# Expert weights in the matmuls' layout from DRAM instead of turned on the chip, in a fused attention and mixture-of-experts kernel

## The chip, the cores and the metric

One core of a Trainium2 chip runs the whole kernel in one launch. The metric is device time in microseconds (us); lower is better. What the host does to the inputs before the launch is not in it.

## The reference, cut to what matters

```python
xn = _layernorm(x)                                   # x: [1, 2048, 128]
# attention: 16 heads of 8; q, k, v scaled by cos(phase) * amplitude
scores = einsum('bhid,bhjd->bhij', q, k) / sqrt(8)
scores = scores * cos(2 pi (i - j) / S)
w = softmax(scores);  w = (w + roll(w, 1, axis=-1)) / sqrt(2)
attn = (w @ v) @ Wo
# mixture of experts: E = 8 experts, 2 for each token, F = 352
logits = ...                                         # from xn @ wqkv.T, per token and expert
top_logits, idx = top_k(logits, 2);  scores = softmax(top_logits)
for e in range(8):
    a, g = split(x_rep @ w1[e].T, 2)                 # w1: [8, 704, 128]
    he = silu(a) * g @ w2[e].T                       # w2: [8, 128, 352]
    out += where(expert_ids == e, he, 0)
combined = (out * scores).reshape(N, 2, 128).sum(axis=1)
return x + attn + combined
```

## The kernel before

Each engine has a program of its own, and semaphores order them. After the layer norm, the projections and the routing logits, the rest of the kernel is one long loop of **rounds** (`rounds()`), which TensorE (PE), ScalarE (ACT), VectorE (DVE) and SyncE (SP) all walk in step. There are 1024 attention score tiles (16 heads of 64, each 128 x 512) and five of them in a round, so 205 rounds; a head lasts 12.8. In a round PE makes five score tiles in a ring of five PSUM banks (L1292, in a group of three and one of two), ACT takes the exponential of each group (L665), and PE multiplies four earlier tiles at a time (a quad, L1309) with the head's values. Everything else is laid into the rounds by number:

- Round 11: ranks for the routing (`rank_tokens`), then `assign_slots` on DVE, which gives every token and choice a row in `slots_x`. GpSimd (POOL) waits for it and scatters the normalised rows with 32 indirect DMAs (L564) into tiles of 128 rows that belong to one expert. When they have landed it clears `qe` (L571).
- Rounds 12 to 15: bounds of the second half of the heads and their order (`order_rest`, which ends in `order_ready` 2).
- Rounds 16 to 27: `turn_weights`. SP has fetched all of w1 and w2 in their own layout ahead of the rounds, with 7 DMAs (L459, L461) into `store`. In each round PE transposes two of 24 blocks (L1179, L1181) into the PSUM bank `SIDE_BANK`, and DVE copies them into `w1T` and `w2T` (L916, L918, L919).
- From round `EXPERTS_AT` = 29: 39 expert tiles, two in seven rounds (`expert_step`). Of a tile, PE turns the rows (L1218) in its step 0, multiplies by w1 (`widen`, L1228) in steps 1 and 2, and by w2 (`result`, L1237) in the next tile's step 0. `turn_rows` waits for the rows (`xg_ld`); `widen` waits for that tile's weights (`staged_ld`). All stand in PE's one program, between the score tiles and the quads of the round.
- SP copies each tile's weights from `w1T` and `w2T` to one of four places in `store` (`stage_weights`, L433, L434), with the expert's number read from `expert_of`, three tiles ahead. The first two row pairs (`load_rows`, which waits for all 32 scatters) and the first three tiles' weights are asked for in round 28. In round 29 SP waits for the cleared `qe` and loads the operands of two heads into it.
- Heads 3 to 12 also carry 128 **maximum jobs** (`max_job`, L1326, reduced on DVE, L984), some 13 a head. They end in round 166; the expert tiles end in round 165.
- POOL gathers the results, one indirect DMA (L550) a quad, from quad `GATHER_AT` = 209 on.

Of the kernel before, what the change touches and what calls it, by code (L numbers as in the profile page):

```python
# [37 lines left out]
P = 128  # L38
S = 2048
# [40 lines left out]
SECOND_AT = 12  # L80
WEIGHTS_AT = 16
EXPERTS_AT = 29
ROUNDS_A_PAIR = 7
SQUARES_AT = (4, 5)
HALF_HEADS = H // 2
EARLY = HALF_HEADS - EXACT
GATHER_AT = 209
ISQ8 = float(1.0 / np.sqrt(D))
# [12 lines left out]
MOST = 1e33  # L101
ONES = 4
STAGES = 4
# [5 lines left out]
def build(nc, x, Wq, Wk, Wv, Wo, phase, amp, wqkv, w1, w2, ident_in, desc_in, cs_in, sel_in, tri_in, below_in, count_in, heads_in, earlier_in, out):  # L109
# [11 lines left out]
    with ExitStack() as ctx:  # L121
# [15 lines left out]
        parts_f32 = store[:].bitcast(F32)  # L137
        w1raw = parts_f32[:, 0:E * 2 * NF * DM].rearrange("p (b e h) -> p b e h", b=2 * NF, h=DM)
        w2raw = parts_f32[:, E * 2 * NF * DM:E * (2 * NF * DM + F)].rearrange("p (e f) -> p e f", f=F)
        gathered = parts_f32[:, 3 * S:5 * S].rearrange("p (r t d) -> p r t d", r=2, d=DM)  # L140
# [60 lines left out]
        slot = sb("slot", [P, 2, NT], mybir.dt.uint32)  # L201
        w1T = sb("w1T", [P, E, 2 * F], F32)
        over_w1 = w1T[:].rearrange("p e f -> p (e f)")
        rotated = whole_rotated[0:2] + [over_w1[:, S * i:S * i + S] for i in range(2)]
        squares = [rotated[i][:, 0:S // 2].bitcast(BF16) for i in range(4)]
        w2T = sb("w2T", [P, E, NF, DM], F32)
        xgT = sb("xgT", [P, 2, P], F32)
# [10 lines left out]
        rden = sb("rden", [P, 4, NC, 1], F32)  # L218
        whole_q = w1T[:].rearrange("p e f -> p (e f)")[0:1 + ROWS, 0:S]
        whole_k = w1T[:].rearrange("p e f -> p (e f)")[0:1 + ROWS, S:2 * S]  # L220
        whole_mx = sb("whole_mx", [P, NT], F32)
# [8 lines left out]
        ident_ld, const_ld, wmat_ld, phase_ld, cs_ld = (sem(n) for n in ("ident_ld", "const_ld", "wmat_ld", "phase_ld", "cs_ld"))  # L230
        w_ld, route_ld, head_ld = sem("w_ld"), sem("route_ld"), sem("head_ld")
        dve_step, var_ready, sd_ready, xn_ready = (sem(n) for n in ("dve_step", "var_ready", "sd_ready", "xn_ready"))
# [13 lines left out]
        sums_kept, fine_ready, fine_ps, again_ready = (sem(n) for n in ("sums_kept", "fine_ready", "fine_ps", "again_ready"))  # L246
        tr_ready, wT_ready = sem("tr_ready"), sem("wT_ready")
        xg_ld, y_wr = ([sem(f"{n}{half}") for half in range(2)] for n in ("xg_ld", "y_wr"))
# [70 lines left out]
        def expert_step(r):  # L319
# [3 lines left out]
            return (m, step) if 0 <= m <= TILES and at < 6 else (None, None)  # L323

        def weight_blocks(r):

            i = 2 * (r - WEIGHTS_AT)
            return (i, i + 1) if 0 <= i < E * NF else ()

# [39 lines left out]
        def _(sp):  # L369
# [55 lines left out]
            def stage_weights(m):  # L425

                if m == 0:
                    sp.wait_ge(owner_ready, 1)
                    sp.wait_ge(wT_ready, E * NF)
                after(sp, y_ready, m - STAGES + 1)  # L430
                e = sp.value_load(expert_of[0:1, m:m + 1], min_val=0, max_val=E - 1)
                k = m % STAGES
                sp.dma_start(w1_of[k], w1T[:, bass.ds(e, 1), :].rearrange("p o f -> p (o f)")).then_inc(staged_ld[k], 16)  # L433
                sp.dma_start(w2_of[k], w2T[:, bass.ds(e, 1), :, :].rearrange("p o f h -> p (o f) h")).then_inc(staged_ld[k], 16)  # L434

# [17 lines left out]

            sp.wait_ge(scratch_wr, 16 * 16)
            sp.wait_ge(norm_parts, 4)
            sp.wait_ge(v_ready, 4)
            for b in range(2):
                for f, (f0, rows) in enumerate(FCH):
                    sp.dma_start(w1raw[0:rows, NF * b + f, :, :],  # L459
                                 w1[:, F * b + f0:F * b + f0 + rows, :].rearrange("e p h -> p e h")).then_inc(w_ld, 16)  # L460
            sp.dma_start(w2raw, w2.rearrange("e p f -> p e f")).then_inc(w_ld, 16)  # L461

            for r, _, _ in rounds():
                m, step = expert_step(r)
                for p in range(2, PLAIN):
                    issued = groups_for(PER_HEAD * (p - 1))
                    if r == -(-issued // 2):
                        sp.wait_ge(score_ready, issued)
                        load_head(p)
                if r == SECOND_AT + 3:  # L470
                    store_shifts(1)
                if r == WEIGHTS_AT + E * NF // 2:
                    load_rows(0)
                    load_rows(1)
                    for first in range(STAGES - 1):
                        stage_weights(first)
                if r == EXPERTS_AT:
                    sp.wait_ge(rows_ready, 2)
                    sp.wait_ge(order_ready, 2)
                    for i in range(EXACT):  # L480
                        h = sp.value_load(head_order[0:1, PLAIN + i:PLAIN + i + 1], min_val=0, max_val=H - 1)
                        for half in range(2):
                            load_operands(sp, h, qe[:, i, :], ka[:, 2 + i, :], half, exact_ld)
                if step == 1 and m + STAGES - 1 < TILES:
                    stage_weights(m + STAGES - 1)
                if step == 1 and m % 2 == 1 and m // 2 + 2 < ROW_PAIRS:
                    load_rows(m // 2 + 2)
                if step == 1 and m % 2 == 0 and m >= 2:
                    store_results(m // 2 - 1)
                if step == 1 and m == TILES:  # L490
                    store_results(ROW_PAIRS - 1)
# [34 lines left out]
        def _(pool):  # L526
# [4 lines left out]
            nc.gpsimd.memset(ones[:], 1.0).then_inc(ones_ready, 1)  # L531
            nc.gpsimd.memset(w2T[:, :, NF - 1, :], 0.0).then_inc(ones_ready, 1)

# [39 lines left out]
            for w in range(2 * QUADS, H * QUADS):  # L573
                if w % QUADS == 0 and w // QUADS + 1 < H:
                    pool.wait_ge(pv_done, w)
                    head_values(w // QUADS + 1)
                j = w - GATHER_AT
                if j == 0:
                    for half in range(2):
                        pool.wait_ge(y_wr[half], ROW_PAIRS // 2 * 16)  # L580
                    pool.wait_ge(wT_ready, E * NF)
                if 0 <= j < 2 * NT:
                    pool.wait_ge(pv_done, w)
                    gather_result(j)
# [115 lines left out]
        def _(dve):  # L700
# [209 lines left out]

            def take_weights(i):

                dve.wait_ge(tr_ready, i + 1)
                e, b, bank = i // NF, i % NF, SIDE_BANK
                if b < 2:
                    nc.vector.tensor_copy(w1T[:, e, F * b:F * b + F], ps[:, bank, 0:F]).then_inc(wT_ready, 1)  # L916
                else:
                    nc.vector.tensor_copy(w2T[:, e, 0:2, :], ps[:, bank, 0:2 * DM].rearrange("p (c h) -> p c h", h=DM))  # L918
                    nc.vector.tensor_copy(w2T[0:96, e, 2, :], ps[0:96, bank, 2 * DM:3 * DM]).then_inc(wT_ready, 1)  # L919

            def rows_out(m):
# [71 lines left out]
            for r, jobs, quads in rounds():  # L993
# [10 lines left out]
                if r == SECOND_AT + 3:  # L1004
                    order_rest()
                for i in weight_blocks(r):
                    take_weights(i)
                if step == 0:
# [81 lines left out]
        def _(pe):  # L1090
# [77 lines left out]

            def turn_weights(i):

                e, b, bank = i // NF, i % NF, SIDE_BANK
                if i == 0:
                    pe.wait_ge(w_ld, 7 * 16)
                    pe.wait_ge(order_ready, 2)
                    pe.wait_ge(slot_ready, 1)
                after(pe, wT_ready, i)
                for f, (f0, n) in enumerate(FCH):
                    if b < 2:
                        ins = nc.tensor.transpose(ps[:, bank, f0:f0 + n], w1raw[0:n, NF * b + f, e, :], ident[0:n, 0:n])  # L1179
                    else:  # L1180
                        ins = nc.tensor.transpose(ps[0:n, bank, DM * f:DM * f + DM], w2raw[:, e, f0:f0 + n], ident[:])  # L1181
                ins.then_inc(tr_ready, 1)

            pe.wait_ge(wmat_ld, 4 * 16)
# [26 lines left out]
            def turn_rows(m):  # L1211
# [3 lines left out]
                if m == 0:  # L1215
                    pe.wait_ge(wT_ready, E * NF)
                after(pe, hidT_ready, m)
# [127 lines left out]
            for r, jobs, quads in rounds():  # L1345
# [18 lines left out]
                if r == SECOND_AT + 3:  # L1364
                    turn_peaks(1)
                for i in weight_blocks(r)[0:1]:
                    turn_weights(i)
                expert_work(r)
                for w in quads:
                    weighted_values(w)  # L1370
                    between(w)
                for i in weight_blocks(r)[1:2]:
                    turn_weights(i)
            turn_out(H - 1)
# [80 lines left out]
```

## Time and profile before

| | us |
|---|---|
| median of three runs | 688.54 |
| lowest, highest | 687.61, 947.86 |
| span of the profiled execution | 724.2 |
| mean granted TensorE clock in it | 0.951 |

The span goes from the first to the last instruction. The profiled execution has no other time on record, so its span stands for its own time; it is 35.7 us above the median. The page gives busy shares of 85% for PE, 73% for ACT, 35% for DVE and 11% for POOL. A releaser that the profile can't find is called "remote", and in the chain "another core or an unknown queue".

### The profile page before, as it was taken

The page shows a single profiled execution, that of the slowest core. Times are in us where ns is not written, and L with a number is a line of the kernel's source. Part 1 is how long each engine was busy: PE and PEld are TensorE (multiplying, and loading weights), DVE is VectorE, ACT ScalarE, POOL GpSimd, SP SyncE. Part 2 cuts the span into 40 slices and gives each one's busy share as a digit, 9 for nine tenths or more (in the row PEclk, how much of TensorE's full clock was granted, in tenths as well). Part 3 has the DMA queues.
Part 4 walks back from the last instruction along what each step waited for, and adds up shares of the span by engine and source line. Part 5 has one row for each costly group of instructions (what it writes and reads, how often), then busy time and mean ns, then how long its engine had stood idle before and what let it go on. Part 6 is the DMA issues. An engine that isn't in the chain of part 4 may idle for free.

```text
span 724.2 us, 11825 instructions
## 1 busy us (share of the span) xinstructions
PE 616.4 (85%) x4317; PEld 221.3 (31%) x4317; DVE 257.0 (35%) x587; ACT 526.8 (73%) x489; POOL 82.3 (11%) x95
## 2 busy tenths in 40 slices
PE   3868661499999999999999999999899999888885
PEld 1322110133333333333333333334333333212213
DVE  6662700244124334342434334343424343000042
ACT  2658930278887878777786878778787877999992
POOL 4100077300000000000000000000000000445300
PEclk9978955599999999999999999999999999999999
DMA  8335921002441321212222122223132200111002
GB/s 244 110 118 175 247 77 53 14 1 79 169 138 39 101 85 58 93 62 87 69 82 76 60 89 71 85 72 110 38 111 71 79 8 12 28 30 37 25 1 62
DMA packets 49581, 57.33 MB, mean 79 GB/s; under 512 B 7356, under 2 KB 39126, under 8 KB 49266
## 3 DMA queue, kind: packets, MB, share of 16 engines
q1 hardware_dynamic: 46384, 52.04, 22.7%
q0 software_dynamic: 2048, 4.20, 1.9%
q8 instruction: 37, 0.61, 0.3%
q10 hardware_dynamic: 1090, 0.30, 0.2%
q14 instruction: 22, 0.18, 0.1%
HBM read 21.14 MB, written 13.63 MB: 48 GB/s over the span
## 4 chain that ended last, share of the span: by engine, by line
PE 61%; ACT 13%; issue 12%; DVE 6%; another core or an unknown queue 4%; DMA 1%; ACTq 1%; SPq 0%; DVEq 0%
PE ps L1309 25%; PE ps L1292 12%; ACT big L665 11%; PE ps L1228 7%; PE ps L1237 5%; PE ps L1326 4%; DVE m L984 4%; PE ps L1112 1%; PE ps L1316 1%; PE ps L1179 1%; ACT cs L657 1%; ACTq L591 1%; PE ps L1218 1%; PE ps L1267 1%
## 5 line engine op out<-in xcount | busy, mean ns | idle before, releaser
L665 ACT ACTIVATE big<-ps 128x1536 f32<-128x1536 f32 (+1 forms) x410 | 483.2, 1244 | 149.9 <-PE ps L1292 120.9
L1309 PE MATMUL ps<-big,vh 128*32 128x512 f32 x2048 | 268.5, 614 | 0.0
L1292 PE MATMUL ps<-qa,ka 49*128 49x512 f16 x896 | 161.0, 390 | 54.3 <-ACT big L665 27.6
L984 DVE TENSOR_REDUCE m<-ps 128x1 f32<-128x512 f32 x128 | 88.5, 692 | 125.7 <-PE ps L1326 125.7
L1292 PEld LDWEIGHTS ps<-qa,ka 49*128 49x128 f16 x896 | 38.7, 94 | 208.9 <-ACT big L665 154.3
L1228 PE MATMUL ps<-xgT,store 128*128 128x128 f32 (+1 forms) x468 | 72.5, 292 | 0.0
L1309 PEld LDWEIGHTS ps<-big,vh 128*32 128x32 f32 x2048 | 45.8, 110 | 71.7 <-issue 56.6
L1228 PEld LDWEIGHTS ps<-xgT,store 128*128 128x128 f32 (+1 forms) x468 | 55.8, 182 | 25.5 <-issue 25.5
L546 POOL COPY vh<-vaug 128x144 f32 x16 | 5.1, 320 | 503.8 <-PE ps L1309 481.1
L1326 PE MATMUL ps<-ka,attnT 49*128 49x512 f16 x128 | 48.5, 379 | 15.3 <-DVE m L984 15.2
L931 DVE SCALAR_TENSOR_TENSOR cs<-cs,ps 128x384 f32<-128x384 f32 x39 | 21.6, 555 | 59.2 <-ACT cs L657 59.2
L564 POOL DMA_INDIRECT slots_x<-attnT,slot x32 | 31.1, 973 | 53.4 <-DVE slot L901 44.1
L1237 PE MATMUL ps<-store,cs 128*128 128x128 f32 (+1 forms) x234 | 36.5, 292 | 0.0
L967 DVE COPY osb<-ps 128x512 f32<-128x512 f32 x16 | 11.0, 686 | 66.7 <-PE ps L1309 66.7
L550 POOL DMA_INDIRECT store<-slots_y,slot x32 | 30.5, 953 | 30.2 <-PE ps L1309 26.0
L1237 PEld LDWEIGHTS ps<-store,cs 128*128 128x128 f32 (+1 forms) x234 | 29.1, 191 | 12.5 <-issue 12.5
L1326 PEld LDWEIGHTS ps<-ka,attnT 49*128 49x128 f16 x128 | 11.9, 93 | 64.5 <-issue 61.6
L1292 PE MATMUL ps<-attnT,ka 49*128 49x512 f16 x128 | 24.5, 384 | 7.9 <-ACT big L665 6.6
L940 DVE SCALAR_TENSOR_TENSOR cs<-cs,ps 128x384 f32<-128x384 f32 x39 | 21.6, 555 | 25.6 <-PE ps L1228 25.2
L924 DVE COPY xgT<-ps 128x128 f32<-128x128 f32 x39 | 11.4, 292 | 44.3 <-PE ps L1218 44.3
L657 ACT ACTIVATE cs<-ps 128x384 f32<-128x384 f32 x39 | 19.0, 487 | 5.2 <-PE ps L1228 5.2
L1112 PE MATMUL ps<-xnT,wmat 128*64 128x512 f32 x64 | 18.6, 678 | 0.0
(172 smaller groups left out, 270.3 us busy)
## 6 DMA issues: line engine op xcount, KB each, us to landing
store<-w1T SPq DMA_DIRECT2D x39, 352.0 KB, 2.5
store<-w2T SPq DMA_DIRECT2D x39, 192.0 KB, 2.6
qk_parts<-store SPq DMA_DIRECT2D x16, 256.0 KB
qa<-qk_parts SPq DMA_DIRECT2D x27, 128.0 KB
slots_x<-vh SPq DMA_DIRECT2D x5, 512.0 KB, 6.5
cs<-slots_x SPq DMA_DIRECT2D x20, 128.0 KB, 2.5
slots_y<-y SPq DMA_DIRECT2D x19, 128.0 KB, 2.4
store<-in_L_ffn_w SPq DMA_DIRECT2D x4, 512.0 KB, 6.5
```

The costliest lines, as they stand in the source:

```text
L550: nc.gpsimd.indirect_dma_start(gathered[:, r, t, :], None, slots_y, bass.IndirectOffsetOnAxis(ap=slot[:, r, t:t + 1], axis=0)).then_inc(ga ...
L564: nc.gpsimd.indirect_dma_start(slots_x, bass.IndirectOffsetOnAxis(ap=slot[:, r, t:t + 1], axis=0), xn[:, t, :], None).then_inc(scattered, 16)
L657: nc.scalar.activation(turned_gate[:, m % 2, :], ps[:, SIDE_BANK, 0:FP], ACT.Tanh, scale=0.5).then_inc(gate_ready, 1)
L665: nc.scalar.activation(probs[:, prob_of(tiles[0]):prob_of(tiles[-1]) + 1, :], ps[:, bank_of(tiles[0]):bank_of(tiles[-1]) + 1, :], ACT.Exp, ...
L931: nc.vector.scalar_tensor_tensor(turned_gate[:, k, :], turned_gate[:, k, :], 1.0, ps[:, SIDE_BANK, 0:FP], ALU.add, ALU.mult).then_inc(a_ta ...
L984: nc.vector.tensor_reduce(m4[:, NT * r + i, c:c + 1], ps[:, O_BANKS[(p - 1) % 2], :], AX, ALU.max).then_inc(m_reduced, 1)
L1112: ins = nc.tensor.matmul(ps[64 * half:64 * half + 64, PROJ_BANKS[n % 4], :], wmat[:, which, 64 * g:64 * g + 64], xnT[:, CW * c:CW * c + CW ...
L1228: ins = nc.tensor.matmul(ps[0:n, SIDE_BANK, P * f:P * f + P], w1_of[m % STAGES][:, F * b + f0:F * b + f0 + n], xgT[:, m % 2, :], start=Tru ...
L1237: ins = nc.tensor.matmul(ps[:, SIDE_BANK, FP:FP + DM], hidT[0:n, m % 2, f, :], w2_of[m % STAGES][0:n, f, :], start=f == 0, stop=f == NF - 1)
L1292: ins = nc.tensor.matmul(ps[:, bank_of(n), :], k[at:at + KQ, P * o:P * o + P], q[at:at + KQ, CW * c:CW * c + CW], start=True, stop=True, t ...
L1309: ins = nc.tensor.matmul(ps[32 * c:32 * c + 32, O_BANKS[p % 2], :], vh[:, p % 2, o + 8 * b, :], probs[:, prob_of(n), :], start=k == 0, sto ...
L1326: nc.tensor.matmul(ps[:, O_BANKS[(p - 1) % 2], :], qe[at:at + KQ, r, P * i:P * i + P], ka[at:at + KQ, 2 + r, CW * (c % 2):CW * (c % 2) + C ...
```

## The change

The host transposes w1 to [8, 128, 704], and pads, splits and transposes w2 to [8, 128, 3, 128]. `stage_weights` takes a tile's weights from these arrays in DRAM rather than from `w1T` and `w2T`. The loads of w1 and w2 into `store`, `turn_weights`, `take_weights`, both buffers and POOL's clearing of a part of `w2T` are gone. What else lived in `w1T` has a buffer of its own, `second`. `EXPERTS_AT` goes from 29 to 19, and the round in which SP asks for the first rows and weights from 28 to 17; `GATHER_AT` goes from 209 to 201. The waits for the turned weights become waits for `order_ready` and `slot_ready` on PE (in `turn_rows(0)`), and for `scratch_wr`, `norm_parts` and `v_ready` on SP.

```diff
-WEIGHTS_AT = 16
-EXPERTS_AT = 29
+EXPERTS_AT = 19
-GATHER_AT = 209
+GATHER_AT = 201
...
-        w1T = sb("w1T", [P, E, 2 * F], F32)
-        rotated = whole_rotated[0:2] + [over_w1[:, S * i:S * i + S] for i in range(2)]
+        second = sb("second", [P, 2, S], F32)
+        rotated = whole_rotated[0:2] + [second[:, i, :] for i in range(2)]
-        w2T = sb("w2T", [P, E, NF, DM], F32)
...
                 if m == 0:
                     sp.wait_ge(owner_ready, 1)
-                    sp.wait_ge(wT_ready, E * NF)
+                    sp.wait_ge(scratch_wr, 16 * 16)
+                    sp.wait_ge(norm_parts, 4)
+                    sp.wait_ge(v_ready, 4)
                 after(sp, y_ready, m - STAGES + 1)
                 e = sp.value_load(expert_of[0:1, m:m + 1], min_val=0, max_val=E - 1)
                 k = m % STAGES
-                sp.dma_start(w1_of[k], w1T[:, bass.ds(e, 1), :].rearrange("p o f -> p (o f)")).then_inc(staged_ld[k], 16)
-                sp.dma_start(w2_of[k], w2T[:, bass.ds(e, 1), :, :].rearrange("p o f h -> p (o f) h")).then_inc(staged_ld[k], 16)
+                sp.dma_start(w1_of[k], w1[bass.ds(e, 1), :, :].rearrange("o p f -> (o p) f")).then_inc(staged_ld[k], 16)
+                sp.dma_start(w2_of[k], w2[bass.ds(e, 1), :, :, :].rearrange("o p f h -> (o p) f h")).then_inc(staged_ld[k], 16)
...
-            for b in range(2):
-                for f, (f0, rows) in enumerate(FCH):
-                    sp.dma_start(w1raw[0:rows, NF * b + f, :, :],
-                                 w1[:, F * b + f0:F * b + f0 + rows, :].rearrange("e p h -> p e h")).then_inc(w_ld, 16)
-            sp.dma_start(w2raw, w2.rearrange("e p f -> p e f")).then_inc(w_ld, 16)
...
-                if r == WEIGHTS_AT + E * NF // 2:
+                if r == EXPERTS_AT - 2:
                     load_rows(0)
                     load_rows(1)
                     for first in range(STAGES - 1):
                         stage_weights(first)
...
-                for i in weight_blocks(r):
-                    take_weights(i)
...
                 if m == 0:
-                    pe.wait_ge(wT_ready, E * NF)
+                    pe.wait_ge(order_ready, 2)
+                    pe.wait_ge(slot_ready, 1)
                 after(pe, hidT_ready, m)
...
-                for i in weight_blocks(r)[0:1]:
-                    turn_weights(i)
                 expert_work(r)
                 for w in quads:
                     weighted_values(w)
                     between(w)
-                for i in weight_blocks(r)[1:2]:
-                    turn_weights(i)
```

## Rows read from the trace of the kernel before

**Rows 1.** Windows: length, busy us by engine, then granted clock, DMA share, GB/s.

```profile
144.90:176.20 31.30, 31.13 (x226) 11.33 (x225) 12.73 (x32) 25.56 (x22) 0.32 (x1) 1.00 0.10 27
179.40:205.40 26.00, 24.74 (x180) 9.19 (x178) 4.63 (x15) 21.33 (x21) 0.00 (x0) 1.00 0.53 183
577.10:612.90 35.80, 34.05 (x244) 13.37 (x244) 13.23 (x27) 27.82 (x27) 0.32 (x1) 1.00 0.06 17
615.00:705.70 90.70, 79.80 (x566) 17.64 (x566) 12.64 (x45) 84.89 (x76) 31.13 (x34) 1.00 0.09 24
```

**Rows 2.** The same stretches, score matmuls (L1292) alone; five are a round.

```profile
144.90:176.20 31.30, 9.01 (x55) 2.37 (x55) 1.00 0.10 27
179.40:205.40 26.00, 8.03 (x45) 1.93 (x45) 1.00 0.53 183
577.10:612.90 35.80, 9.69 (x55) 2.29 (x55) 1.00 0.06 17
615.00:705.70 90.70, 34.87 (x185) 8.19 (x185) 1.00 0.09 24
```

**Rows 3.** Timeline of ACT, rounds 14 to 16: start, us, instruction, idle before and releaser.

```profile
97.02 2.43 ACT L665 ACTIVATE big<-ps 128x1536 f32<-128x1536 f32 x2 [2.35 <-PE ps L1292]
105.60 1.45 ACT L665 ACTIVATE big<-ps 128x1536 f32<-128x1536 f32 x1 [6.15 <-remote]
...
128.08 1.45 ACT L665 ACTIVATE big<-ps 128x1536 f32<-128x1536 f32 x1 [18.64 <-remote]
132.29 1.02 ACT L665 ACTIVATE big<-ps 128x1024 f32<-128x1024 f32 x1 [2.76 <-remote]
```

**Rows 4.** Timeline of PE, rounds 3, 14 to 17 and 30.

```profile
60.81 0.82 PE L1292 MATMUL ps<-qa,ka 49*128 49x512 f16 x5
61.56 1.07 PE L1309 MATMUL ps<-big,vh 128*32 128x512 f32 x8
...
98.53 0.60 PE L1292 MATMUL ps<-qa,ka 49*128 49x512 f16 x3 [1.05 <-issue]
...
129.58 1.03 PE L1292 MATMUL ps<-qa,ka 49*128 49x512 f16 x3 [17.50 <-issue]
...
139.18 0.82 PE L1179 MATMUL ps<-ident,store 128*128 128x128 f32 x3 [5.21 <-issue]
...
142.84 1.69 PE L1309 MATMUL ps<-big,vh 128*32 128x512 f32 x8
144.92 0.82 PE L1292 MATMUL ps<-qa,ka 49*128 49x512 f16 x5
...
182.89 0.93 PE L1228 MATMUL ps<-xgT,store 128*128 128x128 f32 x6
```

**Rows 5.** Timeline of POOL: the first two and the last of the 32 scatters, and what follows them.

```profile
89.74 1.16 POOL L564 DMA_INDIRECT slots_x<-attnT,slot  x1 [44.11 <-DVE slot L901]
91.20 0.97 POOL L564 DMA_INDIRECT slots_x<-attnT,slot  x1 [0.30 <-issue]
...
129.54 0.96 POOL L564 DMA_INDIRECT slots_x<-attnT,slot  x1 [0.30 <-issue]
131.82 3.51 POOL L571 MEMSET attnT<- 128x4096 f16 x1 [1.31 <-DMA slots_x<-attnT,slot]
```

**Rows 6.** Timeline of SP's DMA issues in round 28: two row pairs, then the first tile's weights.

```profile
174.21 0.91 SPq L416 DMA_DIRECT2D cs<-slots_x  x2
177.95 0.59 SPq L433 DMA_DIRECT2D store<-w1T  x1
178.68 0.51 SPq L434 DMA_DIRECT2D store<-w2T  x1
```

**Rows 7.** DMA issues: count, KB of each, median us from issue to landing.

```profile
store<-w1T SPq DMA_DIRECT2D x39, 352.0 KB, 2.5
store<-w2T SPq DMA_DIRECT2D x39, 192.0 KB, 2.6
...
cs<-slots_x SPq DMA_DIRECT2D x20, 128.0 KB, 2.5
...
store<-in_L_ffn_w SPq DMA_DIRECT2D x4, 512.0 KB, 6.5
```

**Rows 8.** Windows of 10 us around the scatters, columns as in rows 1.

```profile
90.00:100.00 10.00, 7.93 (x52) 2.01 (x52) 1.40 (x6) 5.40 (x5) 7.67 (x8) 0.67 0.34 101
...
120.00:130.00 10.00, 0.42 (x3) 0.13 (x3) 0.00 (x0) 1.45 (x1) 7.56 (x9) 0.50 0.16 52
...
140.00:150.00 10.00, 9.83 (x59) 3.09 (x58) 3.25 (x9) 3.90 (x4) 0.00 (x0) 0.79 0.01 2
```

More of the change, by code:

```diff
@@ L101 @@
 MOST = 1e33
-ONES = 4
+ONES = 3
 STAGES = 4
@@ L137, in build @@
         parts_f32 = store[:].bitcast(F32)
-        w1raw = parts_f32[:, 0:E * 2 * NF * DM].rearrange("p (b e h) -> p b e h", b=2 * NF, h=DM)
-        w2raw = parts_f32[:, E * 2 * NF * DM:E * (2 * NF * DM + F)].rearrange("p (e f) -> p e f", f=F)
         gathered = parts_f32[:, 3 * S:5 * S].rearrange("p (r t d) -> p r t d", r=2, d=DM)
@@ L201, in build @@
         slot = sb("slot", [P, 2, NT], mybir.dt.uint32)
-        w1T = sb("w1T", [P, E, 2 * F], F32)
-        over_w1 = w1T[:].rearrange("p e f -> p (e f)")
-        rotated = whole_rotated[0:2] + [over_w1[:, S * i:S * i + S] for i in range(2)]
+        second = sb("second", [P, 2, S], F32)
+        rotated = whole_rotated[0:2] + [second[:, i, :] for i in range(2)]
         squares = [rotated[i][:, 0:S // 2].bitcast(BF16) for i in range(4)]
-        w2T = sb("w2T", [P, E, NF, DM], F32)
         xgT = sb("xgT", [P, 2, P], F32)
@@ L218, in build @@
         rden = sb("rden", [P, 4, NC, 1], F32)
-        whole_q = w1T[:].rearrange("p e f -> p (e f)")[0:1 + ROWS, 0:S]
-        whole_k = w1T[:].rearrange("p e f -> p (e f)")[0:1 + ROWS, S:2 * S]
+        whole_q = second[0:1 + ROWS, 0, :]
+        whole_k = second[0:1 + ROWS, 1, :]
         whole_mx = sb("whole_mx", [P, NT], F32)
@@ L230, in build @@
         ident_ld, const_ld, wmat_ld, phase_ld, cs_ld = (sem(n) for n in ("ident_ld", "const_ld", "wmat_ld", "phase_ld", "cs_ld"))
-        w_ld, route_ld, head_ld = sem("w_ld"), sem("route_ld"), sem("head_ld")
+        route_ld, head_ld = sem("route_ld"), sem("head_ld")
         dve_step, var_ready, sd_ready, xn_ready = (sem(n) for n in ("dve_step", "var_ready", "sd_ready", "xn_ready"))
@@ L246, in build @@
         sums_kept, fine_ready, fine_ps, again_ready = (sem(n) for n in ("sums_kept", "fine_ready", "fine_ps", "again_ready"))
-        tr_ready, wT_ready = sem("tr_ready"), sem("wT_ready")
         xg_ld, y_wr = ([sem(f"{n}{half}") for half in range(2)] for n in ("xg_ld", "y_wr"))
@@ L323, in expert_step @@
             return (m, step) if 0 <= m <= TILES and at < 6 else (None, None)
-        def weight_blocks(r):
-            i = 2 * (r - WEIGHTS_AT)
-            return (i, i + 1) if 0 <= i < E * NF else ()
         def rounds():
@@ L452, in _ @@
             sp.dma_start(kept_x, xnT[:, 0:S]).then_inc(x_kept, 16)
-            sp.wait_ge(scratch_wr, 16 * 16)
-            sp.wait_ge(norm_parts, 4)
-            sp.wait_ge(v_ready, 4)
-            for b in range(2):
-                for f, (f0, rows) in enumerate(FCH):
-                    sp.dma_start(w1raw[0:rows, NF * b + f, :, :],
-                                 w1[:, F * b + f0:F * b + f0 + rows, :].rearrange("e p h -> p e h")).then_inc(w_ld, 16)
-            sp.dma_start(w2raw, w2.rearrange("e p f -> p e f")).then_inc(w_ld, 16)
             for r, _, _ in rounds():
@@ L531, in _ @@
             nc.gpsimd.memset(ones[:], 1.0).then_inc(ones_ready, 1)
-            nc.gpsimd.memset(w2T[:, :, NF - 1, :], 0.0).then_inc(ones_ready, 1)
             for c in range(NC):
@@ L580, in _ @@
                         pool.wait_ge(y_wr[half], ROW_PAIRS // 2 * 16)
-                    pool.wait_ge(wT_ready, E * NF)
+                    pool.wait_ge(scratch_wr, 16 * 16)
+                    pool.wait_ge(norm_parts, 4)
                 if 0 <= j < 2 * NT:
@@ L909, in _ @@
             choose()
[L911 to L919, printed above, removed]
             def rows_out(m):
@@ L1167, in rank_tokens @@
                 nc.tensor.matmul(ps[:, 5, FP + E:FP + 2 * E], ones[:], tokens[:], start=True, stop=True).then_inc(rank_ps, 1)
[L1169 to L1182, printed above, removed]
             pe.wait_ge(wmat_ld, 4 * 16)
@@ L1447 @@
         arrays[f"in_{name}"] = np.ascontiguousarray(inputs[name])
+    w2_rows = np.zeros((E, DM, FP), np.float32)
+    w2_rows[:, :, 0:F] = arrays["in_L0_ffn_w2"]
+    arrays["in_L0_ffn_w1"] = np.ascontiguousarray(arrays["in_L0_ffn_w1"].transpose(0, 2, 1))
+    arrays["in_L0_ffn_w2"] = np.ascontiguousarray(w2_rows.reshape(E, DM, NF, P).transpose(0, 3, 2, 1))
     arrays.update(shape_constants)
```

## The prediction

> **What bounds the kernel now.** I read the windows first, because the rounds change their content in stages and an average over the span says little. The score matmuls alone are the clock to read them by: five are a round, so a window divided by its count gives the length of a round. With weights being turned (rounds 17 to 27) it is 31.3 / 11 = 2.85 us; with expert tiles alone (29 to 37) 26.0 / 9 = 2.89; with expert tiles and maximum jobs (the last eleven, 155 to 165) 35.8 / 11 = 3.25; with neither (167 to 203) 90.7 / 37 = 2.45 [rows 2]. In the first three PE is busy for 95 to 99% of the window, in the last for 88% while ACT is busy for 94% [rows 1]. So a plain round belongs to ACT and has about 0.29 us of room on PE, and whatever is laid into it beyond that lengthens it.
>
> Then the timeline of rounds 14 to 17, where the profile loses most. Scores of round 14 begin at 98.53, those of round 17 at 144.92 [rows 4]: 46.4 us for three rounds. ACT stands still for 6.15, 18.64 and 2.76 us with a releaser that the profile doesn't know [rows 3], while POOL issues its 32 scatters without a break from 89.7 to 130.5, one in 1.27 us, and sees them landed at 131.8 [rows 5]. Outside this stretch the stream leaves nothing to shorten: five scores take 0.82 us and a quad 1.07 at full clock [rows 4].
>
> **Profile against time.** The span is 724.2, the median 688.54: 35.7 us less. Three rounds with turning in them would take 3 x 2.85 = 8.6 us instead of 46.4, which is 37.8 less. I take it from this near equality that the timed executions don't have the standstill, that about nothing is to be added around the span, and that round 17 begins there at about 144.9 - 35.7 = 109.2. That is an inference from two numbers; no row shows a timed execution.
>
> **The change, part by part.** (a) *Weights not turned.* Twelve rounds of 2.85 lose (2.85 - 2.45) = 0.40 us each, 4.8 us, most of PE's work on the 72 transposes being hidden under ACT already. DVE's copies and SP's seven loads are beside the path. In the trace PE also waits 5.21 us for the head order before the first block [rows 4]; without the standstill little of that is left, 0 to 2 us. POOL's cleared piece of `w2T` lies before work that POOL waits for anyway: nothing.
>
> (b) *Expert tiles ten rounds earlier.* Ten rounds without jobs go from plain to 2.89, +4.4 us. Ten rounds at the other end lose the expert work and keep the jobs. No stage of the trace has jobs alone: the bounds are 2.45 (all hidden in PE's room) and 3.25 (nothing gained). I take 2.5, near the plain row, since the jobs of a round add 3.25 - 2.89 = 0.36 us and the room is 0.29. So -7.5 us, between -8.0 and 0. If nothing else happened, (a) and (b) would give 688.5 - 4.8 + 4.4 - 7.5 = 681.4, a little less with the order wait.
>
> (c) *A tile's weights from DRAM.* The same 39 x 2 transfers of 352 and 192 KB, 2.5 and 2.6 us to landing out of SBUF [rows 7], and asked for three tiles (some 30 us) ahead. From DRAM the nearest rows are the w1 loads, 6.5 us for 512 KB with up to seven in flight [rows 7]; the 128 KB of rows from DRAM take 2.5. Both are far under 30, so only the first tile counts: +0 to +4 us, of which I take 0.3. The Trainium skill speaks against small fetches: "DMA: Bandwidth & Descriptors", section Bandwidth, asks for batches of 1 MiB or more and tabulates 138 GB/s at 64 KB and 341 at 1 MB. By these the first 352 KB would need, as an estimate, up to 2.6 us for their bytes, hence about 2 us more than the row with its fixed part; the sum would be 705 instead of 703. For the other 38 tiles cover of 30 us makes the rule harmless here.
>
> (d) *The new wait.* This decides. SP now asks for the first rows in round 17, but `load_rows(0)` still waits for all 32 scatters, and PE's `turn_rows(0)` now stands in round 19. By the times above, round 19 starts at 109.2 + 2 x 2.45 = 114.1 in a timed execution, and the scatters land at 131.8, since their start (89.7, released by DVE's slots of round 11, ahead of the standstill [rows 5]) and, as I take it, POOL's pace don't move. Behind `turn_rows(0)` in PE's program are that round's quad, all later scores, and so ACT's exponentials; nothing fills the hole. Before, the same wait stood on SP in round 28, about 109.2 + 11 x 2.85 = 140.6, after the scatters had landed. Behind the wait on SP come two row loads (0.91 us), 2.8 us until the first weights are issued, 0.73 to the second issue, and 2.6 to landing [rows 6, 7]: 131.8 + 0.9 + 2.8 + 0.7 + 2.6 = 138.8. The rows land at about 134.3; PE turns them, does one quad and five scores, and stands at the first `widen` at about the same 139. SP's exact-head operands in round 19 come behind all this and have twenty rounds.
>
> **The sum.** Before, the first `widen` is at 182.9 [rows 4] and the end at 724.2: 541.3 us of rounds 30 to 204 and the tail. After, the same stretch starts ten rounds earlier and gains 10 x 2.89 of expert-only rounds, loses 10 x 3.25 of full ones and gains 10 x 2.5 of jobs alone: +21.4. From 138.8 (+0.3 for DRAM) that gives 139.1 + 541.3 + 21.4 = 701.8. After the hole the clock is down: in the trace it is 0.50 while PE is nearly idle and 0.79 in the ten us after PE works again [rows 8], and a quad still takes 1.69 us at 142.8 [rows 4]. Most of that falls before the first `widen`; I add 1.5. **703.3 us**, against 688.5: 14.8 us slower (+2.1%), as 21.9 us of hole, clock and fetch less 7.1 of shorter rounds. This sum starts at an absolute time in the trace, so it holds for a timed execution as far as nothing lies around the span (0 to 3 us).
>
> **Rivals.**
> - *The scatters are quicker when nobody traces (not slower than before).* The hole exists only because POOL needs 1.27 us a scatter, 0.97 of it inside the instruction [rows 5]. If timed executions save the 0.30 between them, the last lands 9.3 us earlier: 694. At 0.55 us each they end before round 17 asks and the whole change shows: 681. For it: whatever stops PE and ACT in the profile may slow POOL. Against: POOL's pace is the same to 0.01 us before, during and after the standstill. It decides from a scatter end of about 108.
> - *The standstill is in the timed executions too,* and the 35.7 us lie elsewhere. Then the scores of round 19 come at about 144, after the weights' 138.8: no hole, and the order wait of 5.2 us is real and goes too [rows 4]. That is 4.8 + 5.2 - 4.4 + 7.5 = 13.1 us less: 675. Against it: the pace rows leave no place for 35.7 us.
> - *The restart is dearer.* First weights at the 6.5 us of the queued loads (+4), clock at half for longer (+2), jobs alone at 2.9 (+4): 709 to 713.
> - *The change does what it says and more:* a job beside no expert work costs nothing and the order wait is real in timed executions: 673, if the first rival also holds fully.
>
> **How the numbers follow.** Forecast case 0.50 (698 to 707), first rival 0.20 (681 to 697), second 0.13 (671 to 679), third 0.10, fourth 0.07. Slower by over 2% means above 702.3, and about 2% is what a measurement here can tell from no change: 0.28 of the forecast case and the third rival's 0.10 lie there, 0.38. Faster by over 2% is below 674.8: the fourth and half of the second, 0.13. The rest, 0.49, is within. The likeliest case's own range is 698 to 707; to hold eight in ten it reaches down through the first rival and half of the second, and up to the lower half of the third: 675 to 710.
>
> **What the changed profile would show.** No L1179 or L1181, and rounds 16 to 18 at 2.45 outside any standstill. PE's first L1218 not before 134, its idle time ended by the row load, with POOL's last scatter at about 129.5 as before. Since the profiled execution lost these 30 us anyway, its span should *fall*, to 703 to 714, although the time rises. Full rounds at 3.2 until about round 155, then ten at 2.5, then 2.45. The prediction is wrong if the first L1218 comes before 125, if the time and the span both fall by the same amount (second rival), or if a later `widen` waits for its weights.

## The result, and the profile after

| | before | after |
|---|---|---|
| median, us | 690.72 (4 runs) | 706.09 (4 runs, 700.50 to 709.38) |
| ratio, 95% interval | 1 | 1.0216 (1.0154 to 1.0277) |
| span of the profiled execution | 724.2 | 704.6 |
| its time | not on record | 706.40 |

The change made the kernel slower by 2.2%, while the span of the profiled execution fell by 19.6 us. The interval leaves no doubt that it is slower, but not that it is slower by over 2%. The ratio leaves out the disturbed 947.86 us of before. Of the changed kernel, time is span plus 1.8 us in all four runs. These four lie 8.9 us apart, so their median alone tells nothing of a difference of 2 us.

First the hole. The timeline of PE of the changed kernel (start, us, line, and in brackets the idle time before):

```profile
110.36 1.06 PE L1265 MATMUL ps<-big,vh 128*32 128x512 f32 x8
111.39 0.60 PE L1248 MATMUL ps<-qa,ka 49*128 49x512 f16 x3
112.30 0.39 PE L1248 MATMUL ps<-qa,ka 49*128 49x512 f16 x2 [0.31 <-ACT big L647]
136.31 0.48 PE L1174 MATMUL ps<-ident,cs 128*128 128x128 f32 x1 [23.62 <-DMA cs<-slots_x]
136.72 1.94 PE L1265 MATMUL ps<-big,vh 128*32 128x512 f32 x8
138.59 1.46 PE L1248 MATMUL ps<-qa,ka 49*128 49x512 f16 x5
139.97 1.65 PE L1184 MATMUL ps<-xgT,store 128*128 128x128 f32 x6
```

L1174 is the transpose of the first tile's rows (the first row turn), in round 19, whose scores begin at 111.39. PE then stands for 23.62 us until the rows are there. Who held them is in the timelines of POOL and of SP:

```profile
92.04 1.16 POOL L545 DMA_INDIRECT slots_x<-attnT,slot  x1 [48.84 <-DVE slot L883]
...
131.91 0.97 POOL L545 DMA_INDIRECT slots_x<-attnT,slot  x1 [0.30 <-issue]
134.21 3.51 POOL L552 MEMSET attnT<- 128x4096 f16 x1 [1.32 <-DMA slots_x<-attnT,slot]
```

```profile
134.18 0.92 SPq L405 DMA_DIRECT2D cs<-slots_x  x2
136.17 0.36 SPq L424 DMA_DIRECT2D store<-in_L_ffn_w  x1
136.71 0.36 SPq L425 DMA_DIRECT2D store<-in_L_ffn_w  x1
```

The scatters are as in [rows 5], 1.27 us apart, landed at 134.2; SP asks for the rows within 0.1 us, and they are there 2.1 us later. The chain of work that ended last holds "POOL slots_x L545 4%" on the page, and no POOL on the page of before: for a while the kernel is only as fast as POOL scatters.

The stages after it, score matmuls (L1248) alone, five a round, as in [rows 2]: expert tiles alone (rounds 23 to 37), with jobs (38 to 154), jobs alone (156 to 165), neither (167 to 203):

```profile
149.10:193.50 44.40, 13.17 (x75) 3.23 (x75) 1.00 0.37 110
193.50:564.60 371.10, 101.49 (x585) 24.93 (x585) 1.00 0.25 73
567.30:592.70 25.40, 9.15 (x50) 2.13 (x50) 1.00 0.05 14
595.50:686.10 90.60, 34.66 (x185) 8.15 (x185) 1.00 0.08 20
```

That is 2.96, 3.17, 2.54 and 2.45 us a round. The DMA issues (count, KB, median us to landing) answer to [rows 7]; the source is DRAM now:

```profile
store<-in_L_ffn_w SPq DMA_DIRECT2D x39, 352.0 KB, 3.0
store<-in_L_ffn_w SPq DMA_DIRECT2D x39, 192.0 KB, 3.1
```

And the standstill of [rows 3, 4] isn't there: rounds 14 and 19 start at 98.8 and 111.4, 2.5 us a round, with the scatters running beside them.

### The profile page after: what moved, and what is told of

Same layout as the page of the kernel before. It is cut to its first block, busy times and chain, and to the rows that moved or that the text cites. A ratio compares the mean times of both kernels' runs of the same rounds, so it can differ in the third digit from the quotient of the medians.

```text
span 704.6 us, 11718 instructions
## 1 busy us (share of the span) xinstructions
PE 607.3 (86%) x4245; PEld 214.0 (30%) x4245; DVE 243.9 (35%) x555; ACT 526.1 (75%) x489; POOL 81.7 (12%) x94
## 4 chain that ended last, share of the span: by engine, by line
PE 60%; issue 14%; ACT 12%; DVE 6%; POOL 4%; DMA 2%; ACTq 1%; SPq 0%; POOLq 0%; DVEq 0%
PE ps L1265 26%; PE ps L1248 12%; ACT big L647 11%; PE ps L1184 7%; PE ps L1193 5%; PE ps L1282 4%; POOL slots_x L545 4%; DVE m L956 4%; PE ps L1082 1%; ACT cs L639 1%; PE ps L1272 1%; ACTq L573 1%; PE ps L1174 1%; DMA shift_rows<-shift 1%; PE ps L1223 1%
## 5 line engine op out<-in xcount | busy, mean ns | idle before, releaser
L1248 PE MATMUL ps<-qa,ka 49*128 49x512 f16 x896 | 163.2, 393 | 26.1 <-ACT big L647 18.7
L1248 PEld LDWEIGHTS ps<-qa,ka 49*128 49x128 f16 x896 | 38.8, 94 | 193.0 <-ACT big L647 163.1
L1282 PE MATMUL ps<-ka,attnT 49*128 49x512 f16 x128 | 48.4, 378 | 14.9 <-DVE m L956 14.7
L545 POOL DMA_INDIRECT slots_x<-attnT,slot x32 | 31.2, 976 | 58.1 <-DVE slot L883 48.8
L1193 PEld LDWEIGHTS ps<-store,cs 128*128 128x128 f32 (+1 forms) x234 | 29.0, 190 | 12.3 <-issue 12.3
L1248 PE MATMUL ps<-attnT,ka 49*128 49x512 f16 x128 | 24.4, 383 | 7.9 <-ACT big L647 7.9
L1174 PE MATMUL ps<-ident,cs 128*128 128x128 f32 x39 | 10.9, 279 | 23.6 <-DMA cs<-slots_x 23.6
```

The costliest lines, as they stand in the source:

```text
L545: nc.gpsimd.indirect_dma_start(slots_x, bass.IndirectOffsetOnAxis(ap=slot[:, r, t:t + 1], axis=0), xn[:, t, :], None).then_inc(scattered, 16)
L1193: ins = nc.tensor.matmul(ps[:, SIDE_BANK, FP:FP + DM], hidT[0:n, m % 2, f, :], w2_of[m % STAGES][0:n, f, :], start=f == 0, stop=f == NF - 1)
L1248: ins = nc.tensor.matmul(ps[:, bank_of(n), :], k[at:at + KQ, P * o:P * o + P], q[at:at + KQ, CW * c:CW * c + CW], start=True, stop=True, t ...
L1282: nc.tensor.matmul(ps[:, O_BANKS[(p - 1) % 2], :], qe[at:at + KQ, r, P * i:P * i + P], ka[at:at + KQ, 2 + r, CW * (c % 2):CW * (c % 2) + C ...
```

## The experiments

Twelve runs. All but e5, the kernel before, are the changed kernel with the edit shown or named; of e7 only the main part is shown. Ratios are to the kernel before, run beside each.

**e1: half of the scatters.**

```diff
-                    sp.wait_ge(scattered, 2 * NT * 16)
+                    sp.wait_ge(scattered, NT * 16)
...
-                for t in range(NT):
+                for t in range(NT if r == 0 else 0):
...
-            pool.wait_ge(scattered, 2 * NT * 16)
+            pool.wait_ge(scattered, NT * 16)
```

> The changed kernel with 16 of the 32 scatters (the rows of every token's second choice are left out, and both waits ask for 16), tiles from round 19. Hole theory: the rows are asked for some 20.4 us earlier (16 x 1.27), PE's wait before the first row turn shrinks from 23.6 us to 2 to 5, and the time falls by 18 to 21 us, to 685 to 688. Rival (PE waits for weights that now come from DRAM, or the span is longer for another reason): the wait stays above 15 us and the time above 698.

Measured 688.49 us, ratio 0.9948 (0.9923 to 0.9972). The waits of PE in its profile:

```profile
PE ps L1174 <- DMA cs<-slots_x: 2.9, 1, 2.9
```

Rows turned at 117.0 instead of 136.3, a wait of 2.9 instead of 23.6, span 687.5 instead of 704.6. The time is 0.5 us above the expected range, the wait inside its own. The hole theory holds, and with it the cause: nothing but the number of scatters changed. The kernel leaves half of the rows out, so it is a probe and no version to use.

**e2, e3: tiles from round 24 and from 27**, in e3:

```diff
-EXPERTS_AT = 19
+EXPERTS_AT = 27
-GATHER_AT = 201
+GATHER_AT = 207
```

> The changed kernel with tiles from round 24 and gathers from quad 205. Hole theory: rows still turned at about 136.3, hole about 12 us instead of 23.6, first row turn to the end 568.3 - 5 x 2.14 = 557.6: time 693 to 697. Rival (starting earlier is what the time depends on, every round later costs): 706 or more.

> The changed kernel with tiles from round 27 and gathers from quad 207. Hole theory: hole 3 to 5 us, the clock hardly falls, 136.3 + 568.3 - 8 x 2.14 = 687.5 span less up to 2 of clock: time 685 to 689. Rival: 706 or more.

Measured 692.82 (1.0013, 0.9988 to 1.0037) and 691.64 (0.9993, 0.9959 to 1.0027). The hole shrinks as it must, to 11.5 and 5.2 us, rows turned at 136.5 and 137.8. From the first row turn to the end e2 takes 556.8 (forecast 557.6) and e3 552.0 (551.2). e3 missed its range by 2.6 us: its scatters landed 1.5 us later, and I had taken off up to 2 us for a clock that would hardly fall, where it fell all the same. (Two of its ten runs took 686.8 us, at a mean granted clock of 0.978 and 0.980, the other eight 690.1 to 694.6 at 0.961 to 0.968.) Its PE timeline:

```profile
137.78 0.47 PE L1174 MATMUL ps<-ident,cs 128*128 128x128 f32 x1 [5.21 <-DMA cs<-slots_x]
138.18 1.94 PE L1265 MATMUL ps<-big,vh 128*32 128x512 f32 x8
```

A quad takes 1.94 us after 5.2 us of idleness, as after 23.6.

**e4, e11: tiles from round 29**, as before the change, weights from DRAM, no turning (`GATHER_AT` = 209). e11 is e4's kernel, run again.

> The changed kernel with tiles from round 29 and gathers from quad 209, as before the change: what is left is weights from DRAM and no turning. Hole theory: no wait, round 29 at about 135 to 137, time 682 to 686, that is 4 to 8 us under the kernel before (twelve rounds of turning at 0.40 us, and up to 2 of order wait). Rival (weights from DRAM cost something in every tile): at or above the kernel before, 690.

> The kernel of e4 again: 682 to 686, 1.2% under the kernel before.

Measured 684.23 (0.9884, 0.984 to 0.9928) and 685.04 (0.9904, 0.9871 to 0.9938). So the weights' part of the change is a gain of about 1.1%, and all of the loss is in the ten rounds. The first `widen` waits 0.98 us for its weights in e4 and 1.29 in e11, and nothing waits for rows. In e4:

```profile
141.61 0.93 PE L1184 MATMUL ps<-xgT,store 128*128 128x128 f32 x6 [0.98 <-DMA store<-in_L_ffn_w]
```

**e5: the kernel before, profiled again.**

> The kernel before, unchanged, profiled a second time. My reading of the first profile: its standstill beside the scatters (27.6 us of ACT waits without a known releaser) belongs to that execution and not to the kernel, so this span is 686 to 692, rounds 14 to 17 take some 9 to 12 us instead of 46.4, and the scatters still take 1.27 us each. Rival (the kernel before always stands still there): span near 724 again.

Measured 691.49, span 689.5. The PE timeline of rounds 15 to 17 (L1292 scores, L1179 turned weights), to set beside [rows 4]:

```profile
100.13 1.07 PE L1292 MATMUL ps<-qa,ka 49*128 49x512 f16 x5
101.13 0.19 PE L1154 MATMUL ps<-ident,peak 8*1 8x8 f32 x2
101.25 1.06 PE L1309 MATMUL ps<-big,vh 128*32 128x512 f32 x8
102.27 0.60 PE L1292 MATMUL ps<-qa,ka 49*128 49x512 f16 x3
103.19 0.39 PE L1292 MATMUL ps<-qa,ka 49*128 49x512 f16 x2 [0.31 <-ACT big L665]
105.51 0.82 PE L1179 MATMUL ps<-ident,store 128*128 128x128 f32 x3 [1.93 <-issue]
106.25 1.94 PE L1309 MATMUL ps<-big,vh 128*32 128x512 f32 x8
...
110.37 0.82 PE L1292 MATMUL ps<-qa,ka 49*128 49x512 f16 x5
```

Rounds 14 and 17 start at 97.64 and 110.37: 12.7 us, not 46.4. POOL's scatters run from 92.26 to landing at 134.45, at the old pace. The standstill belonged to one execution. The wait for the head order is real: 1.93 us of idleness before the first block, and a quad of 1.94 us after it. Set beside e4, rounds 14 to 16 take 12.7 us against 8.5, and rounds 17 to 28 take 34.6 against 29.9: the order wait with what follows it and round 16's two blocks cost 4.3, the rest of the turning 4.7. (On the absolute axis round 17 comes only 3.1 us later, 110.4 against 107.3, because e4 was 1.2 behind at round 14, for a reason that the last section shows.) From round 29 on e4 gives 1.1 back, about its wait for the first weights. That leaves 8 us, and e4's ratio is 8 us too.

**e6, e9: PE kept busy in the hole**, by 150 and then 212 transposes that nobody reads (they are extra work).

```diff
+                if m == 0:
+                    pe.wait_ge(order_ready, 2)
+                    pe.wait_ge(slot_ready, 1)
+                    for _ in range(212):
+                        nc.tensor.transpose(ps[:, SIDE_BANK, 0:P], ident[:], ident[:])
                 pe.wait_ge(xg_ld[m // 2 % 2], m // 4 * 16 + 16)
                 after(pe, xgT_ready, m)
-                if m == 0:
-                    pe.wait_ge(order_ready, 2)
-                    pe.wait_ge(slot_ready, 1)
```

> The changed kernel with 150 transposes of the identity, which nobody reads, ahead of the wait in the first row turn. They need some 18 to 22 us and lie inside the hole of 23.6 us. Theory: the granted clock stays at its upper level, the hole ends at the same time (rows at 136.3), and only the low clock after it goes: 1 to 3 us faster than the changed kernel, 703 to 705. Rival (the low clock after an idle stretch is a large part of what the hole costs): 5 us or more. If the filler outlasts the rows, slower.

> As e6, but with 212 transposes instead of 150: e6's took 16.6 us (0.111 us each) and left PE idle for 8.2 us before the rows, and the clock was low after them all the same, so it said nothing. 212 need 23.5 us and end within about 1 us of the rows. Theory: the clock stays up, the stretch from the first row turn to the first widen takes 1.8 to 2.6 us instead of 3.7, and the time is 2 to 4 us under the changed kernel's 706: 702 to 704. Rival (the low clock costs nothing that lasts): 705 to 707.

Measured 707.46 (1.0207, 1.0143 to 1.0272) and 706.15 (1.0203, 1.0173 to 1.0232). e6 is above its expected 703 to 705 and told nothing of the clock, which fell in the 8.18 us it left free. e9 is in its rival's range. Its PE timeline:

```profile
111.57 23.36 PE L1172 MATMUL ps<-ident 128*128 128x128 f32 x212
136.30 0.33 PE L1176 MATMUL ps<-ident,cs 128*128 128x128 f32 x1 [1.37 <-DMA cs<-slots_x]
136.56 1.07 PE L1267 MATMUL ps<-big,vh 128*32 128x512 f32 x8
137.56 0.82 PE L1250 MATMUL ps<-qa,ka 49*128 49x512 f16 x5
139.83 0.93 PE L1186 MATMUL ps<-xgT,store 128*128 128x128 f32 x6 [1.45 <-DMA store<-in_L_ffn_w]
```

Its windows and those of the changed kernel, 130 to 140 us (busy us by engine, then granted clock, DMA share, GB/s):

```profile
130.00:140.00 10.00, 7.18 (x61) 5.37 (x59) 0.29 (x1) 1.45 (x1) 5.79 (x4) 1.00 0.40 117
```

```profile
130.00:140.00 10.00, 3.69 (x15) 0.69 (x15) 0.29 (x1) 0.34 (x1) 5.79 (x4) 0.50 0.39 118
```

The clock stays at its upper level (2.4 GHz) where it was at the lower, and the quad takes 1.07 us instead of 1.94. Up to the first `widen` nothing is won: that now waits 1.45 us for its weights and begins at 139.83, against 139.97 without the filler. Behind it something is: the first `widen` takes 0.93 us instead of 1.65 and the two quads after it 1.92 instead of 2.36. Round 21 of e9, then of the changed kernel:

```profile
142.55 0.82 PE L1250 MATMUL ps<-qa,ka 49*128 49x512 f16 x5
```

```profile
143.85 0.82 PE L1248 MATMUL ps<-qa,ka 49*128 49x512 f16 x5
```

Of these 1.3 us, 1.2 are left in round 204, the last (684.95 against 686.16). They are lost after the rounds, in the output projection, which the edit does not touch. Again e9, then the changed kernel:

```profile
692.64 3.44 PE L1225 MATMUL ps<-wo_mod,attnT 128*128 128x128 f32 x16
```

```profile
693.85 2.05 PE L1223 MATMUL ps<-wo_mod,attnT 128*128 128x128 f32 x16 [0.24 <-ACT attnT L655]
```

e9's granted clock is 0.57 between 692 and 696. e1 has such a fall in the same place (3.00 us) without a filler; in the twelve other profiles these matmuls take 2.05. So the low clock after the hole costs 1.3 us, and only the part of it before the first `widen` is hidden under the fetch; the equal spans (704.8 and 704.6) come from a second fall of the clock at the end. Whether the filler brings that fall about is not shown. My expectation of 2 to 4 us fell.

**e7: weights from SBUF**, laid out by the host, fetched whole in round 15, copied by tile; tiles from round 29.

```diff
+                    sp.wait_ge(square_ps, 2)
+                    sp.dma_start(w1T[:], w1.rearrange("e p f -> p e f")).then_inc(w_ld, 16)
+                    sp.dma_start(w2T[:], w2.rearrange("e p f h -> p e f h")).then_inc(w_ld, 16)
...
-                sp.dma_start(w1_of[k], w1[bass.ds(e, 1), :, :].rearrange("o p f -> (o p) f")).then_inc(staged_ld[k], 16)
+                sp.dma_start(w1_of[k], w1T[:, bass.ds(e, 1), :].rearrange("p o f -> p (o f)")).then_inc(staged_ld[k], 16)
```

> Tiles from round 29, no turning, weights laid out by the host, but fetched whole once into SBUF in round 15 and copied by tile from there as in the kernel before. Against the same kernel with weights from DRAM by tile (684.2): theory (the fetch is hidden behind three tiles) the same within 2 us, 682 to 686. Rival (DRAM reads by tile cost in every tile): faster by 4 us or more, under 680.

Measured 684.63 (0.9891, 0.9848 to 0.9934), against 684.23 and 685.04 by tile from DRAM: the same. The 0.4 to 0.5 us by which a fetch from DRAM lands later (3.0 and 3.1 us, against 2.6 and 2.6 in e7) are hidden behind three tiles. The first `widen` waits 1.13 us for its weights here too, so that wait, as in e4 and e11, is not one for DRAM: SP asks for the first weights only behind the rows.

**e8: tiles from round 28, weights asked for ahead of the rows** (`GATHER_AT` = 208).

```diff
-                    load_rows(0)
-                    load_rows(1)
                     for first in range(STAGES - 1):
                         stage_weights(first)
+                    load_rows(0)
+                    load_rows(1)
```

> Tiles from round 28, gathers from quad 208, and SP asks for the first three tiles' weights ahead of its wait for the scatters. Theory: rows turned at about 137, unimpeded round 28 at 134 to 135, so a hole of 2 to 3 us against 2.1 us won by one round earlier: 683 to 687, no better than from 29. Rival (27 was slow for some other reason than the hole and the clock after it): 690.

Measured 691.22 (0.9981, 0.9958 to 1.0004). The rival's number came out, by a mistake of mine, and the theory was not tested. SP's timeline:

```profile
132.46 0.24 SPq L396 DMA_DIRECT2D qa<-shift_rows  x1
133.76 0.36 SPq L424 DMA_DIRECT2D store<-in_L_ffn_w  x1
...
137.54 0.58 SPq L425 DMA_DIRECT2D store<-in_L_ffn_w  x1
138.16 0.94 SPq L405 DMA_DIRECT2D cs<-slots_x  x2
```

In round 26 SP loads a head's operands and is free only at 132.7. The six weight fetches it then issues first last to 138.1, so the rows are asked for 3.7 us after the scatters' landing at 134.5; PE waits 7.7 us, not 2 to 3.

**e10, e12: tiles from round 30 and 31** (`GATHER_AT` = 210 and 211), rows first again.

> Tiles from round 30, gathers from quad 210, rows asked for ahead of weights as in the changed kernel. Theory: no hole at 29 any more, so each later round only adds its 2.1 us: 685 to 687, not under tiles from 29.

> Tiles from round 31, gathers from quad 211. Tiles from 30 gave 681.1 where I expected 685 to 687; 29 gave 684 and 685. If what each later round adds (2.1 us) holds and 30 won by how the tile steps fall on rounds with two quads or a job, 31 gives 682 to 687. If starting later is better by itself, under 680.

Measured 681.12 (0.9834, 0.9802 to 0.9867) and 682.24 (0.9847, 0.9815 to 0.988). I had expected 30 to be slower than 29; 31 is within its expectation. These are the fastest versions of the study, 1.5 to 1.7% under the kernel before and, dividing the ratios, 3.7% (e10) under the changed one. The intervals of e10 and of e11, run beside it, just don't meet. In e10's timeline nothing waits for rows or weights:

```profile
141.06 0.39 PE L1248 MATMUL ps<-qa,ka 49*128 49x512 f16 x2 [0.31 <-ACT big L647]
141.38 0.33 PE L1174 MATMUL ps<-ident,cs 128*128 128x128 f32 x1
141.64 1.07 PE L1265 MATMUL ps<-big,vh 128*32 128x512 f32 x8
142.64 1.07 PE L1248 MATMUL ps<-qa,ka 49*128 49x512 f16 x5
143.64 0.93 PE L1184 MATMUL ps<-xgT,store 128*128 128x128 f32 x6
```

From the start of round 29 to the end, tiles from 29 take 545.6 us (e4) and 545.9 (e11), from 30 543.2 and from 31 542.9. Of the 2.4 us between e4 and e10, 1.7 lie in rounds 29 and 30, 6.3 us against 4.6, where e4 has its 1 us of waiting for weights and the first tile's work. Rounds 31 to 59 would give another 1.7 (91.0, 89.3 and 90.9 us for tiles from 29, 30 and 31), but by round 204 only 0.8 of that is left (521.0, 520.2 and 520.2 us from round 31). How the seven-round step of the tiles falls on rounds with two quads and on jobs may be what moves these, but no run separates that: open.

## Why the prediction came out

The forecast was 703.3 us and 14.8 us slower; measured were 706.09 and 15.4 by the medians (14.9 by the ratio). It names the right step, (d), and most of its terms came out:

- *The timed executions don't have the standstill.* Shown by e5. Round 17 was put at 109.2 and is at 110.4. "About nothing around the span" was 1.8 us. The rival "the standstill is in the timed executions too" is out.
- *(d) The scatters' pace is the same when the rest doesn't stand still.* 1.27 us, last landing at 134.2 for 131.8: in this execution they start at 92.0 instead of 89.7, and at 92.0 to 94.7 in the twelve profiles after it, so the first profile's start was early. The rows came 2.1 us after SP asked. Round 19 was put at 114.1 and is at 111.4, so the hole, 23.6 us, is longer than the sum had it, but only its end counts. e1 shows that it is the scatters'. The rival of quicker scatters is out: the profiled execution is itself a timed one (706.40), at the old pace.
- *The first `widen`* was put at 139.1 and is at 139.97. Two misses nearly offset each other here: the scatters are 2.4 us late, and SP's gap between rows and weights is 1.1 us (135.10 to 136.17) instead of 2.8. That is luck.
- *The stretch from the first `widen` to the end* was to be 562.7 and is 564.6. The ten rounds by which it is longer are as forecast: rounds 21 to 203 take 542.3 us, rounds 31 to 203 of the kernel before 521.0, so 21.3 for the 21.4 of the sum. Its parts were each a little low or high: jobs alone 2.54 for 2.5, full rounds 3.17 for 3.25, tiles alone 2.96 for 2.89. The rest is 0.9 us for a second quad in round 20, where round 30 had one, and 1.2 of low clock, which the next term has.
- *1.5 us for the clock:* 1.3 by e9. The prediction put most of it before the first `widen`; there the fetch covers it, and 1.2 of the 1.3 fall behind it.
- *(a)* 4.8 us for turning and 0 to 2 for the order wait: 4.7 over rounds 17 to 28, and 4.3 over rounds 14 to 16, of which, as an estimate from 4.7 over eleven turning rounds, 0.4 are turning. The order wait was mis-sized: it costs about 3.9, since PE's idleness is followed by a slow quad. None of this shows in the changed kernel, where the hole swallows whatever comes before it.
- *(a) and (b) together:* 688.5 - 4.8 + 4.4 - 7.5 is 680.6 and not 681.4, so the shorter rounds are 7.9 and not 7.1. The forecast doesn't rest on this, since its sum starts at an absolute time.
- *(c)* A tile's weights land in 3.0 and 3.1 us instead of 2.5 and 2.6; e7 against e4 shows no cost. Other transfers land later too: the rows, whose source did not change, in 3.2 us instead of 2.5 (2.5 again in e7). What delays them was not tried. The Trainium skill asks for batches of 1 MiB or more ("DMA: Bandwidth & Descriptors", section Bandwidth), and by the estimate worked out from its table the first tile would have come some 2 us later. Here it is 0.5 us later and the others are hidden, so no run shows a cost of the small fetches.
- *The span falls while the time rises:* 704.6, within the 703 to 714.

The 2.8 us by which the median is above the forecast are 0.9 at the first `widen`, 0.4 in the stretch after it (564.6 for 562.7 and 1.5) and 1.8 around the span, less 0.3 by which the median is below the profiled execution.

What was mis-sized beyond that is the price of a later start. The sum has 2.14 us a round; from the first row turn to the end 19 takes 568.3, 24 556.8, 27 552.0, 29 544.9, 30 539.8, 31 537.2. Up to 29 that is 2.3 a round on average, but between 29 and 30 it is 5.1, and so the best start isn't the first one without a hole for the rows: in e4 the first weights land some 4 us after the rows, and with tiles from 29 PE still waits 1 us for them.

## What to carry to other kernels

When a transfer's consumer is moved earlier in a program written out by hand, look for what its data wait for, and put that time on the absolute axis of the trace: here 32 indirect DMAs at 1.27 us each set the earliest useful round, and all that was won ahead of it was lost. Hold the span of the one profiled execution against the timed ones before reading its largest stall as a cost: here some 34 us of it (46.4 us for three rounds against 12.7) were not in the second profile of the same kernel, and a schedule laid to the first one (round 19 there begins at 150.5) has a hole of 23.6 us in the profile of the changed kernel. A separate change of place and of data source should be timed apart; by the ratios the source, with the turning and the order wait gone, was worth -1.1% (e4, e11), the place +3.3% on top.

## What the runs showed of the hardware that was not expected

- The standstill of the first profile (ACT idle 27.6 us with an unknown releaser, beside the scatters) did not come back in any of the thirteen later profiles, all with the same kind of scatters. What it was stays open. Its order fits matmuls that ended late: ACT's two exponentials of round 14 and DVE's read of the bound turned in it begin at 105.60, 108.41 and 108.45, in the order in which PE had issued their matmuls at 98.5 to 99.8. That was only read, not tried.
- After 1.93 us of idleness on PE a quad took 1.94 us instead of 1.06 (e5), as after 5.2 (e3); after 1.37 us it took 1.07 (e9).
- The same idleness does not always bring the clock down. In round 12 PE waits 2.85 to 2.86 us for DVE in every profile. In seven of the thirteen later ones the clock falls there, and rounds 11 to 13 take 12.3 to 12.5 us; in the six others it stays up, and they take 10.9. e4, where it fell, and e11, the same kernel, where it did not:

```profile
92.95 0.57 PE L1103 MATMUL ps<-sel,second 128*128 128x8 bf16 x16 [2.86 <-DVE sel L744]
93.45 3.35 PE L1265 MATMUL ps<-big,vh 128*32 128x512 f32 x16
```

```profile
94.19 0.54 PE L1103 MATMUL ps<-sel,second 128*128 128x8 bf16 x16 [2.85 <-DVE sel L744]
94.66 1.92 PE L1265 MATMUL ps<-big,vh 128*32 128x512 f32 x16
```

- The timed runs of one kernel go the same way: of the changed kernel 700.50 us at a mean granted clock of 0.973 and 709.38 at 0.952. Where they differ is not on record. A difference of 1 or 2 us between two kernels is better read from rounds of their profiles than from the ends.
- A low clock right after a wait is free only as far as another transfer ends later than the slowed work. In e9 that held up to the first `widen`, and no further.
